# Second attention of a four-layer kernel: value products of eight heads gathered in one PSUM bank before they are copied, transposed and divided

### What does this kernel compute?

```python
A1 = jnp.einsum('bhqd,bhkd->bhqk', Q1, K1) * scaling      # 16 heads, Dh = 8
A2 = jnp.einsum('bhqd,bhkd->bhqk', Q2, K2) * scaling
A1, A2 = jnp.where(causal, A1, neg_inf), jnp.where(causal, A2, neg_inf)
attn = jax.nn.softmax(A1, axis=-1) - lam[None, :, None, None] * jax.nn.softmax(A2, axis=-1)
O = jnp.einsum('bhqk,bhkd->bhqd', attn, V)                # V is 16 wide
O = O / jnp.sqrt(jnp.mean(O * O, axis=-1, keepdims=True) + EPS) * rms_scale * (1.0 - LAMBDA_INIT)
return O.transpose(0, 2, 1, 3).reshape(B, N, H * 2 * Dh) @ Wo
```

### Which lines change?

In the second attention the products of two groups of four heads now go to the two halves of bank 4 (columns 0 to 255 and 256 to 511). One copy of 512 columns, four transposes into the four quarters of bank 7, one reciprocal, one multiplication with the factors, one division and one sum follow per eight heads, in four rounds per batch (heads 10, 18, 26, 34 for the copy, two slots later the transposes, one more the division) where there were eight, one for every four heads. `CTS`, `RC` and `CX2` are twice as wide. The value products are as many as before, and so are the 128x128 transposes. The other three attentions (PK = 2) have NS, widths and slots as before.

```diff
-    NS = NU // PK
+    NS = NU // 2
+    WIDE = T if PK == 2 else 2 * T
...
-        CTS = sb("CTS", [P, 2, T])
-        RC = sb("RC", [P, 2, 4 * PK])
+        CTS = sb("CTS", [P, 2, WIDE])
+        RC = sb("RC", [P, 2, 8])
...
-            CX2 = sb("CX2", [P, 2, 4, VW])
+            CX2 = sb("CX2", [P, 2, 8, VW])
...
-        copy_at = {(4 * PK * (s + 1) + 2) % NH: (s, (4 * PK * (s + 1) + 2) // NH) for s in range(NS)}
-        turn_at = {4 * PK * (s + 1) + 4: s for s in range(NS)}
+        copy_at = {(8 * (s + 1) + 2) % NH: (s, (8 * (s + 1) + 2) // NH) for s in range(NS)}
+        turn_at = {8 * (s + 1) + 4: s for s in range(NS)}
...
             def copy_set(b, s):
-                after(act, pv_done, b, PK * (s + 1))
+                after(act, pv_done, b, 2 * (s + 1))
                 after(act, t_ready, b, s - 1)
-                nc.scalar.copy(CTS[:, s % 2, :], V_BANK[:, 0:T]).then_inc(ct_ready.sem, 1)
+                nc.scalar.copy(CTS[:, s % 2, :], V_BANK[:, 0:WIDE]).then_inc(ct_ready.sem, 1)
...
-                s, a = u // PK, u % PK
+                s, a = u // 2, u % 2
+                c0 = a * T if PK == 1 else 0
+                first, last = PK == 1 or a == 0, PK == 1 or a == 1
...
-                        o = V_BANK[32 * g:32 * g + 32, P if n and causal else 0:T]
+                        o = V_BANK[32 * g:32 * g + 32, c0 + (P if n and causal else 0):c0 + T]
...
                 for n in range(2):
-                    mm = pe.transpose(bank[7][:, n * P:(n + 1) * P], CTS[:, s % 2, n * P:(n + 1) * P], c.ID)
+                    for a in range(WIDE // T):
+                        to = n * (WIDE // 2) + a * P
+                        mm = pe.transpose(bank[7][:, to:to + P], CTS[:, s % 2, a * T + n * P:a * T + (n + 1) * P], c.ID)
...
-                o = bank[7][:, 0:T].rearrange("p (n g x) -> p n g x", n=2, g=4 * PK)
+                o = bank[7][:, 0:WIDE].rearrange("p (n g x) -> p n g x", n=2, g=8)
...
-                lam = NLAM[:, 2 * s:2 * s + 2].unsqueeze(1).to_broadcast([P, 2, 2])
-                v.tensor_tensor(RC[:, :, 1:4:2], RC[:, :, 1:4:2], lam, ALU.mult).then_inc(dif_ready.sem, 1)
+                lam = NLAM[:, 4 * s:4 * s + 4].unsqueeze(1).to_broadcast([P, 2, 4])
+                v.tensor_tensor(RC[:, :, 1:8:2], RC[:, :, 1:8:2], lam, ALU.mult).then_inc(dif_ready.sem, 1)
...
-                v.tensor_tensor(CX[:, j, :, 2 * s:2 * s + 2, :], CX2[:, :, 0:4:2, :], CX2[:, :, 1:4:2, :], ALU.add).then_inc(dif_ready.sem, 1)
+                v.tensor_tensor(CX[:, j, :, 4 * s:4 * s + 4, :], CX2[:, :, 0:8:2, :], CX2[:, :, 1:8:2, :], ALU.add).then_inc(dif_ready.sem, 1)
```

More of the change, by code:

```diff
@@ L403, in attention_phase @@
         burst_at = lambda h: ((h - 5) // 4 % NU, 0 if h >= 5 else -1) if h % 4 == 1 else None
-        copy_at = {(4 * PK * (s + 1) + 2) % NH: (s, (4 * PK * (s + 1) + 2) // NH) for s in range(NS)}
-        turn_at = {4 * PK * (s + 1) + 4: s for s in range(NS)}
+        copy_at = {(8 * (s + 1) + 2) % NH: (s, (8 * (s + 1) + 2) // NH) for s in range(NS)}
+        turn_at = {8 * (s + 1) + 4: s for s in range(NS)}
         turned_at = {p + 1: s for p, s in turn_at.items()}
         late = lambda h, at: [(s, p // NH) for p, s in at.items() if p % NH == h]
-        L_LAST = 4 * PK * NS + 4 - NH
+        L_LAST = 8 * NS + 4 - NH
         L_COMBINE = L_LAST + 2
@@ L411, in attention_phase @@
         L_OUT, L_TMP = L_CTT + 1, L_CTT + (1 if diff else 2)
-        turned_users = [(p % NH, 0, -(p // NH), cx_ready, s + 1) for s, p in enumerate(4 * PK * (s + 1) + 4 for s in range(NS))]
+        turned_users = [(p % NH, 0, -(p // NH), cx_ready, s + 1) for s, p in enumerate(8 * (s + 1) + 4 for s in range(NS))]
         bank7_users = sorted(turned_users + [(L_OUT, 1, -1, tmp_ready, 1)]
@@ L644, in values @@
                         w = VX[:, j, n * (SV // PK) + v // PK, x:x + 2, :].rearrange("p q x -> p (q x)")
-                        o = V_BANK[32 * g:32 * g + 32, P if n and causal else 0:T]
+                        o = V_BANK[32 * g:32 * g + 32, c0 + (P if n and causal else 0):c0 + T]
                         rhs = PR[:, p % 8, n * T:min(NC, n * T + T)]
-                        mm = pe.matmul(o, w, rhs, start=(a == 0 and n == 0), stop=(a == PK - 1 and n == 1), skip_group_check=True)
+                        mm = pe.matmul(o, w, rhs, start=(first and n == 0), stop=(last and n == 1), skip_group_check=True)
                 mm.then_inc(pv_done.sem, 1)
@@ L775, in turned @@
                     after(v, ctt_ready, b - 2)
-                scale = RC[:, :, :].unsqueeze(3).to_broadcast([P, 2, 4 * PK, VW])
+                scale = RC[:, :, :].unsqueeze(3).to_broadcast([P, 2, 8, VW])
                 if not diff:
```

### Where does the old version spend its time?

One profiled execution on the slowest core, in us unless ns is written; L12 is line 12 of the kernel. 1 busy time (PEld: TensorE's weight loads), 2 busy tenths in 40 slices (PEclk: granted clock), 3 DMA queues, 4 the chain that ended last, 5 costly groups with the idle time before them and its releaser, 6 DMA issues. The chain is left out here.

```text
span 3399.2 us, 64276 instructions
## 1 busy us (share of the span) xinstructions
PE 2593.2 (76%) x19163; PEld 1688.3 (50%) x19188; DVE 2044.0 (60%) x5334; ACT 1321.0 (39%) x2884; POOL 911.5 (27%) x1025
## 2 busy tenths in 40 slices
PE   4888524316878888686958987688879988986999
PEld 3666324214655656535945554566544443444444
DVE  5777672127877888432247776677555566845555
ACT  1556301002655655432416665256532232134221
POOL 2322106852333333254522322334200010001000
PEclk6999666555999999797968997699879988986999
DMA  3333302344333332023421110333200004400000
GB/s 75 51 50 41 134 38 51 50 80 52 50 48 48 47 46 36 33 100 105 144 78 24 25 23 12 42 48 50 49 2 1 0 6 99 99 7 30 1 0 25
DMA packets 154485, 161.36 MB, mean 47 GB/s; under 512 B 30280, under 2 KB 126416, under 8 KB 149712
## 3 DMA queue, kind: packets, MB, share of 16 engines
q1 hardware_dynamic: 127664, 134.21, 20.7%
q0 software_dynamic: 25376, 21.83, 3.2%
q10 hardware_dynamic: 1152, 1.61, 0.1%
HBM read 52.94 MB, written 28.69 MB: 24 GB/s over the span
## 5 line engine op out<-in xcount | busy, mean ns | idle before, releaser
L569 ACT ACTIVATE a1PR<-bank 128x384 f32<-128x384 f32 x512 | 242.6, 492 | 148.3 <-PE bank L626 145.3
L792 DVE TENSOR_REDUCE a1NM<-bank 128x3 f32<-128x384 f32 x512 | 262.9, 548 | 35.2 <-PE bank L608 33.3
L795 DVE TENSOR_REDUCE a2NMQ<-bank 128x2 f32<-128x512 f32 x256 | 168.2, 685 | 64.6 <-PE bank L612 64.4
L569 ACT ACTIVATE a2PR<-bank 128x512 f32<-128x512 f32 x256 | 149.7, 596 | 95.4 <-PE bank L630 93.4
L792 DVE TENSOR_REDUCE a4NM<-bank 128x3 f32<-128x384 f32 x256 | 136.4, 552 | 57.0 <-PE bank L608 55.3
L792 DVE TENSOR_REDUCE a0NM<-bank 128x3 f32<-128x384 f32 x256 | 137.4, 553 | 53.9 <-PE bank L608 51.3
L624 PE MATMUL bank<-a1QH,a1KH 128*128 128x128 bf16 x512 | 116.2, 228 | 57.9 <-ACT a1PR L569 42.1
L569 ACT ACTIVATE a4PR<-bank 128x384 f32<-128x384 f32 x256 | 121.4, 490 | 88.1 <-PE bank L626 87.1
L569 ACT ACTIVATE a0PR<-bank 128x384 f32<-128x384 f32 x256 | 120.1, 489 | 73.0 <-PE bank L626 72.3
L1369 ACT ACTIVATE f2eSG<-bank 128x512 f32<-128x512 f32 x96 | 57.3, 597 | 192.9 <-PE bank L1316 179.7
L1369 ACT ACTIVATE f3eSG<-bank 128x512 f32<-128x512 f32 x88 | 52.6, 597 | 188.6 <-PE bank L1316 188.6
(11 more groups left out here) (644 smaller groups left out, 7885.5 us busy)
## 6 DMA issues: line engine op xcount, KB each, us to landing
lVB<-lV SPq DMA_DIRECT2D x64, 256.0 KB
yWT<-in_w SPq DMA_DIRECT2D x40, 256.0 KB, 3.1
a1QH<-a1SPL SPq DMA_DIRECT2D x96, 64.0 KB
a1KH<-a1SPL SPq DMA_DIRECT2D x96, 64.0 KB
a1QH<-a1QH SPq DMA_DIRECT2D x96, 64.0 KB
a1KH<-a1KH SPq DMA_DIRECT2D x96, 64.0 KB
rows_by_slot<-uZB SPq DMA_DIRECT2D x5, 1040.0 KB
yXG<-rows_by_slot SPq DMA_DIRECT2D x40, 130.0 KB, 3.3
```

What stands on the lines that cost most here:

```text
L569: nc.scalar.activation(PR[:, h % 8, :], bank[2 + h % 2][:, 0:NC], ACT.Exp, scale=SCALE)\
L792: v.tensor_reduce(NM3[:, h, :], S_BANK[h % 3][:, 0:NC].rearrange("p (n k) -> p n k", n=3), AX, ALU.max, negate=True).then_inc(s_used.sem, 1)
L795: v.tensor_reduce(NMQ[:, :, h], S_BANK[h % 3][:, 0:NC].rearrange("p (n k) -> p n k", n=2), AX, ALU.max, negate=True).then_inc(s_used.sem, 1)
```

### How long did it take before?

| | |
|---|---|
| median of 3 runs | 3390.85 (3386.31 to 3391.07) |
| profiled execution | 3401.01, span 3399.2 |
| second attention, first to last Exp (L569) | 831.1 to 1394.6 |
| one batch, from one L872 (VectorE) to the next | 1098.86 to 1134.83 |
| L792 VectorE maximum, 128x384 | 512 times, mean 548 ns |
| L569 ScalarE Exp, 128x384 | 512 times, mean 492 ns |
| L849 VectorE multiply, 128x256 from PSUM | mean 411 ns |
| L624 to L626 and L606 to L608, TensorE | 512 times each, 224 to 229 ns, pipelined |

### Did it help?

New time over old: 0.9962, so close to no change.

The changed kernel takes 3384.7 us (17 runs, 3376.04 to 3389.52) beside 3394.55 us of the kernel before (17 runs). The ratio is 0.9962, 95% interval 0.995 to 0.9975: faster by about 10 us (medians) to 13 us (ratio). A second series, on another occasion, gave 0.9971 (0.9958 to 0.9984), 3384.17 us.

The account below looks back on a forecast made before the run. No engine was full; the TensorE-VectorE exchange set the batch of about 36 us. Terms totalled 4.4 us per batch, 70 us in 16; about 40%, 1.7 us per batch, was taken: 27 us less, 3364 us, between 3342 and 3384.

Parts of the forecast that it names:

- VectorE's saved time: Second attention: four wide rounds per batch take less VectorE time than eight old ones, saving 3.3 us per batch.
- the term of bank 7: Two of TensorE's waits at bank 7, behind the output and ahead of first maxima, go in part: at most 1.1 us per batch.
- the wait for the maxima: TensorE's wait at bank 7 ahead of the first maxima shrinks; the one at the second maxima stays.
- the wide round: VectorE's round of eight heads in the second attention: about 1.26 us against 2.09 for two old rounds.
- The other side, 3410 us: Wide rounds each hold TensorE 0.3 us more, VectorE's saving turns idle: 64 rounds cost 19 us; slower by over 0.2%: 0.06.

### Why was the prediction right in its direction and wrong in its size?

The main cause of the measured 10 us is that TensorE waits less at the shared bank 7 (the PSUM bank through which the transposes, the finished values and the output pass in a fixed order); it is not that VectorE has less to do. In a batch at full clock TensorE waits 0.7 us less behind the output and 0.4 us less ahead of the transposes of the maxima. Of these 1.1 us, 0.7 are kept on average: the batch falls from 34.51 us to 33.43 and 34.14 in turn, as TensorE's wait for the Exp on ScalarE grows from 3.0 us to 3.2 and 4.0. Sixteen times 0.7 us is 11 us, an estimate from these rows that answers to the 10 measured. Three runs bear it out. With the work the same and only the first round moved back to slot 16, right behind the output, 0.7 us of wait came back, a batch at full clock took 34.61 us and the kernel 3405.95 us, 21.8 us more than the changed kernel in the same series. With the VectorE work of the first round alone in two halves, TensorE waited 0.8 us for it and such a batch took 34.57 us. With 2.4 us of VectorE work added to every batch away from bank 7 it took 33.8 us as before and the kernel 3384.37 us, the changed kernel 3384.17 us.

- **Forecast: faster, 3364 us, 27 us less; measured 3384.7 us, 10 us less than the 3394.55 us of the kernel before in the same series.** The direction held, the size was out by more than half, and the time lies just outside the range of 3342 to 3384 us. The forecast started from a median of 3390.85 us of three runs, 3.7 us below that of the series.
- **The term that failed: VectorE's saved time, 3.3 us of the 4.4 us per batch of which "about 40%" was taken, 1.7 us.** It was priced as if each microsecond taken off VectorE bought a part of one. In the batch at full clock VectorE was busy for 2.3 us less, and its wait for scores of TensorE grew from 0.6 to 2.9 us. Its worth on its own is about zero, as the added reciprocals show. Only the term of bank 7 should have stood, "at most 1.1 us per batch", and of it 0.7 us arrived.
- **Right: the waits at bank 7, and their size.** They were forecast at 1.1 us per batch at most, and 1.1 us of them went from the batch at full clock. But the forecast had the wait for the maxima at the first of the two transposes and said that the one at the second stays. In the trace of before the first has no wait, and it is the second that fell from 0.6 to 0.2 us. That both errors leave the sum of 1.1 us as it was is luck.
- **Mis-sized: the wide round.** It was taken at 1.26 us and is 1.44. The factor multiplication of eight columns takes 169 ns at its median but 477 on average, since in 26 of 64 rounds, about twice per batch, it meets a GpSimd instruction. In one round it started at 1088.85 us and took 1.05 us, while a GpSimd subtraction ran from 1088.72 to 1089.88. Before the change the sum of the pair met it instead (226 ns at the median, 386 on average). The Trainium skill, page "GPSIMD Engine Reference", section "1. Specifications", says that GpSimd shares its SBUF interfaces with VectorE and contends with instructions that have two SBUF inputs. The trace agrees: the division, which reads one input from PSUM, took 423 to 426 ns in all 64 rounds.
- **Not foreseen: the turn of the loop and the clock, which hide or double the gain in a single profile.** From the first to the last normalising multiplication of the stage the kernel before took 530.9 us (874.36 to 1405.25). The changed kernel took 513.3 us in its first profile and 520.9 in its second, 18 and 10 us less. The nine early batches outside the turns took 317.0 us before and 303.9 and 305.8 after, 11 to 13 us less. Some 6.4 us of this are four batches of before at a lower clock, counted against 34.5 us each; the second profile of the changed kernel has two such batches. The three with a turn (a turn comes every three batches) took 121.6 us before and 119.1 and 124.7 after, so they gave between 2.5 us less and 3.1 us more. At a turn TensorE stands idle for about 3.5 us (10.4 us in three turns), ScalarE and VectorE with it, and in the second profile of the changed kernel the clock is then at half (1.2 GHz) from 1068 to 1074 us. But the clock is not the gain: over the same 511 us it is 0.95 in the kernel before and 0.94 in that second profile, which has the 10 us of the medians all the same.
- **The other side, 3410 us, did not come, but its mechanism is real.** It supposed that the wide round ahead of the finished values holds TensorE up. In the changed kernel TensorE's matmuls don't wait there outside the turns, but for one wait of 0.7 us in its second profile. With that one round's VectorE work put back to halves of four heads they do, 10.3 us in 13 batches, and the kernel took 3409.07 us. With halves in all four rounds it took 3446.86 us, 52 us more than the kernel before, which has the same VectorE instructions spread over eight slots. So with the old VectorE work gathering the rounds is a loss, and the wide instructions pay it back: less VectorE work is worth something where it shortens the stay at bank 7, and nothing elsewhere.

TensorE's clock is at 1.00 or 0.50 in the traces, with means between them where it changes, and it falls behind stretches in which TensorE is little busy, as 0.24 of 2 us. The Trainium skill, page "TensorE: Matmul & The Clock Gate", section "What's actually happening", puts it so: "the default state is throttled, and activity releases the throttle". The traces agree with the two levels and the fall.

What stays open: why the clock falls in one batch of the kernel before and not in the next, which has the same instructions and the same waits ahead. With a wait put back at bank 7 seven of nine batches outside the turns lost it (four in the kernel before, none and two in the two profiles of the changed kernel). But in the four batches of the kernel before and in the seven with the round in slot 16 the clock fell 1.9 to 3.5 us after the start of the normalising multiplication, and the wait behind the output ends 7.4 us or more after it, so this wait doesn't set it off. With the halves in the first round the wait at bank 7 stands right behind that for the Exp, and in one batch the clock fell only after both (the wait ends at 989.77 us, the clock is at half from 992); there it may take part. That the waits at bank 7 bring the fall is not shown. Of the 21.8 us that the first round in slot 16 cost, 13 follow from the 0.8 us per batch at full clock; the rest isn't traced to a cause. Whether a loop without turns would keep more of the gain was not tried.

### What carries over to other kernels?

Time taken off an engine is worth what the engine behind it waited for it, and no more: read the gain from the waits of the engine that sets the pace, one whole period at a time, not from busy sums. For a buffer that several stages share in a fixed order, the place of a user in that order and the length of its single stay can be worth more than the number of instructions. A wait that is taken away can come back in part at another place: here 1.1 us went and 0.7 were kept. When small rounds are gathered into large ones, check that the larger stay doesn't end behind the next user.

### What did the runs show of the hardware that was not expected?

- At a turn of the loop TensorE, ScalarE and VectorE stand idle at once, TensorE for 3.4 to 3.7 us in the changed kernel and up to 4.3 us in the kernel before, and the clock is at half behind it. These are the rows of the second profile of the changed kernel around one turn, TensorE, ScalarE and VectorE (start, duration, then the idle time ahead):

```profile
1070.15 0.29 PE L625 MATMUL bank<-a1QH,a1KH 128*128 128x128 bf16 x1 [3.71 <-issue]
...
1070.79 0.49 ACT L570 ACTIVATE a1PR<-bank 128x384 f32<-128x384 f32 x1 [3.58 <-PE bank L627]
...
1071.01 0.56 DVE L797 TENSOR_REDUCE a1NM<-bank 128x3 f32<-128x384 f32 x1 [3.36 <-PE bank L609]
```

- The same kernel gave 41.48, 39.35 and 38.31 us for its turns in one execution and 41.58, 41.68 and 41.46 in another. The granted clock over the batch goes with it: 0.84 at 41.48 us and 0.96 at 38.31 us. The three together differ by 5.6 us between the two executions.
- The same wait doesn't always cost the clock: of two batches in a row with the same instructions and the same wait of 1.76 us for the Exp, one went to half clock behind it and took 35.97 us, the other stayed at full clock and took 34.51.
